# Counting node pairs from the last tile and overlapping the last expert tiles in a GNN layer with a mixture of experts

## Chip, core and metric

One core of a Trainium2 chip. The metric is the device time of one execution in microseconds (us), the median of several runs; less is better. Times inside an execution come from the hardware profiler and are counted from the start of its span.

## The reference, cut to what matters

6,250 nodes with 256 features, 206,250 directed edges sorted by destination, then a top-2 mixture of 8 experts. Everything is float32.

```
v   = layernorm(x)
agg = segment_sum(v[src] * edge_weight, dst)        # 206,250 gathered rows of 256
h   = relu(LN(relu(LN((agg + eps*v) @ w1.T + b1)) @ w2.T + b2))
x1  = x + h
z   = layernorm(x1);  p = softmax(z @ Wr + br);  top 2 of 8 experts, weights normalised
out = x1 + sum_k weight_k * (gelu(LN_e(z) @ W1[e] + b1[e]) @ W2[e] + b2[e])
```

## The kernel before

**Tiles and steps.** The edges are cut into 1,612 steps of 128 edges. In each step GpSimd (POOL) gathers 128 rows by an indirect DMA (L476) into a ring of 16, VectorE (DVE) builds a 128x128 selection matrix (L758, seven steps ahead), and TensorE (PE) multiplies both (L541). Sixteen steps make a window; at its end DVE adds the window's sum to two node tiles in a ring of eight (`agg`, L787). POOL may run up to 12 to 16 steps ahead of PE.

**Pairs.** The 49 node tiles are worked on two at a time: tiles 0 and 1, 2 and 3, ..., 46 and 47 are pairs q = 0 to 23, and tile 48 is left alone as q = 24. A pair's work goes: transposes of `agg` (L557), h0t (L384), first product (L564), norm, second product (L582), x1 (L838), its norm, transposes (L590), router logits (L596), softmax and top 2 on DVE, counts (L601, L602), then the slots of its rows in the eight expert queues (L899). POOL then sends the rows to the queues, two DMAs for each tile (L487). After that DVE works out which full expert tiles of 128 rows exist (`expert_list`, `row_list`), and for the last pair also the queue ends and the number of tiles in use (L939 to L942).

**Expert tiles.** Tile j of at most 105 is loaded by SyncE (SP): its rows `x_in` (L331), 1 MB of up weights (L336, ring of three) and the output bias (L340). PE transposes the rows (L609), ScalarE (ACT) scales them (L417), PE does `up` in two halves (L621), ACT the gelu of each half (L428), PE `down` in two halves (L632), DVE adds bias and weight (L954, L956), and POOL adds the rows to `out` by an indirect DMA (L497). 102 tiles hold rows in this input.

**The order of the work** is written out by hand. Each engine runs its own copy of one schedule in program order: `weave` runs `step(n)` for the edges and after it everything whose due beat is at most n; a beat is one edge step, and after step 1,611 beats only order the work. `Plan` gives pair q a beat (16 steps times the windows that it needs, plus 3, and at least 38 after the pair before), and expert tile j a beat: those of pair q at its beat + 63 and 16.5 apart, four for each pair, and those of the last pair 12 apart. Offsets from these beats are written in each engine's block. Pair 23 has beat 1,603 and pair 24 beat 1,641, so both end after the last edge step. Expert tiles 0 to 87 belong to pairs up to 23; tiles 88 to 97 are written out behind pair 24, and tiles 98 to 104 stand behind a branch each, one after another.

**The end.** When the last list is ready, SP writes nine pad blocks over the ends of the queues (L316, L317), and only then loads the first tile of the last pair.

Of the kernel before, what the change touches and what calls it, by code (L numbers as in the profile page):

```python
# [21 lines left out]
X_RING = 4  # L22
W_RING = 3
FIRST_MOE = 63
MOE_EVERY = 16.5
TAIL_EVERY = 10
# [31 lines left out]
class Plan:  # L58


    def __init__(self, nodes, edges, experts):
# [16 lines left out]
        for i, n in enumerate(self.needs):  # L78
            assert n < AGG or self.after[(n - AGG) // 2] < i
        self.MOE = (ROUTED * nodes + experts * (P - 1)) // P  # L80
        self.SURE = -(-ROUTED * nodes // P)
# [5 lines left out]
        for q in range(self.NQ):  # L87
            for k in range(self.new[q]):
                last = q == self.NQ - 1
                at = self.beat[q] + FIRST_MOE + k * (TAIL_EVERY if last else MOE_EVERY)  # L90
                if self.moe_beat:
                    at = max(at, self.moe_beat[-1] + 12)
                self.pair_of.append(q)
                self.moe_beat.append(at)
                self.tail.append(last)


def gnn_moe(nc, x, src_cols, dst_cols, next_dst_cols, weight_cols, epsilon,
# [17 lines left out]
    with ExitStack() as ctx:  # L116
# [37 lines left out]
        for width in (HC, HC, DC * E, E, E * DC, E * DC, 1, E * FC):  # L154
# [5 lines left out]
        stats, moments = sb("stats", [P, GROUP * 6]), sb("moments", [P, GROUP * 2])  # L160
        rstd, shift = sb("rstd", [P, NT]), sb("shift", [P, NT])
        fall_count, flag = sb("fall_count", [P, 1]), sb("flag", [P, 1])
        unordered = sb("unordered", [P, 1], I32)
        first_f, at_f, ok = sb("first_f", [P, W]), sb("at_f", [P, W]), sb("ok", [P, 3 * W])
        first_i, at_i = sb("first_i", [P, W], I32), sb("at_i", [P, W], I32)
# [30 lines left out]
        xt, bias, y_sb = sb("xt", [P, 2, D]), sb("bias", [P, 2, D]), sb("y_sb", [P, 2, D])  # L196
        hid_t = sb("hid_t", [P, 2, FF])
# [30 lines left out]
            "rows_ready", "second_rows_ready", "logits_ready", "shifted_ready", "exponentials_ready", "choice_ready", "counts_ready", "slots_ready", "tile_list_ready"))  # L228
        s_sent = [sem(f"rows_sent{n}") for n in range(2)]
# [3 lines left out]
        s_bias = [sem(f"bias_loaded{r}") for r in range(2)]  # L233
# [16 lines left out]

        def in_tail(j):
            return j >= plan.SURE

        @block.sync
        def _(sp):
# [38 lines left out]
            def pair(q):  # L294
# [7 lines left out]
                if t + AGG < NT:  # L302
                    yield at + 3
                    n = min(2, NT - (t + AGG))
                    s = (t + AGG) % AGG
# [5 lines left out]
                if q == NQ - 1:  # L311
                    yield at + 39
                    sp.wait_ge(s_list, NQ)
# [5 lines left out]
            def load_slots(j):  # L319
# [6 lines left out]
                if plan.tail[j]:  # L326
                    sp.wait_ge(s_pad_rows, 16 * (E + 1))
# [10 lines left out]
                if j >= 2:  # L338
                    sp.wait_ge(s_ys, j - 1)
# [693 lines left out]
```

## Time and profile before

| what | value |
| --- | --- |
| median of 3 runs | 2648.84 us (2647.74 to 2651.97) |
| profiled execution | 2643.94 us, its span 2642.2 us |
| PE busy | 2039.1 us (77%) |
| POOL busy | 1810.5 us (69%) |
| DVE busy | 1252.1 us (47%) |
| ACT busy | 680.4 us (26%) |
| mean granted TensorE clock | 0.886 |

Busy shares are means over stages with different limits: a start in which x is normalised and stored (to 53 us), the edges with everything else woven in (to some 2,374 us), and the expert tiles that are left (to the end). The stages are read one by one.

### The profile page before, as it was taken

Reading aid. Unit: us, or ns where it says so; the run is one execution under the profiler, and the core shown is the slowest. Engines: PE = TensorE matmul, PEld = TensorE weight load, DVE = VectorE, ACT = ScalarE, POOL = GpSimd, SP = SyncE. Lnnn points to the kernel's source line nnn. Section 1 sums busy time; section 2 is a strip of 40 time slices with the busy share of each in tenths; the row PEclk is TensorE's granted clock in tenths of the full one; section 3 lists DMA queues with packets and bytes.
Section 4 is the critical chain, followed back from the end, with each engine's and each line's share of the span. In section 5 each row is a group of like instructions: output and inputs, shape, how many; then the busy total and the mean of one; then the engine's idle time right before and its main releaser. Section 6 shows DMA issues by size and latency. Waiting matters only on the chain. (4 is left out here: it accounts for less than half of the span.)

```text
span 2642.2 us, 35788 instructions
## 1 busy us (share of the span) xinstructions
PE 2039.1 (77%) x9604; PEld 1567.3 (59%) x9604; DVE 1252.1 (47%) x4402; ACT 680.4 (26%) x1539; POOL 1810.5 (69%) x1817
## 2 busy tenths in 40 slices
PE   1677677788788778787778878878879878876676
PEld 0344344666567667665667667666657656765565
DVE  6344454554464455454455456446356446444100
ACT  5000011232233123132133223223223223315222
POOL 1777777777777777777777777777777777761111
PEclk9786787899899889898889889989889889988899
DMA  8943335555556555546555555555655555553543
GB/s 297 332 117 109 112 112 174 166 151 169 174 149 185 170 159 159 166 128 189 171 160 162 169 166 152 173 173 157 175 150 150 173 180 145 174 150 86 148 136 95
DMA packets 205012, 426.58 MB, mean 161 GB/s; under 512 B 37200, under 2 KB 122960, under 8 KB 204816
## 3 DMA queue, kind: packets, MB, share of 16 engines
q0 software_dynamic: 96768, 237.72, 32.8%
q1 hardware_dynamic: 108048, 186.54, 21.6%
q8 instruction: 88, 1.44, 0.2%
q14 instruction: 108, 0.88, 0.1%
HBM read 377.21 MB, written 46.90 MB: 161 GB/s over the span
## 5 line engine op out<-in xcount | busy, mean ns | idle before, releaser
L476 POOL DMA_INDIRECT gathered<-normed_nodes,src_sb x1612 | 1549.5, 961 | 542.8 <-issue 502.6
L541 PE MATMUL window<-gathered,select 128*128 128x256 f32 x3224 | 1065.4, 445 | 441.3 <-DMA gathered<-normed_nodes,src_sb 363.0
L541 PEld LDWEIGHTS window<-gathered,select 128*128 128x128 f32 x3224 | 616.3, 216 | 758.4 <-issue 479.9
L758 DVE TENSOR_SCALAR select<-const,rel_sb,wgt_sb 128x128 f32<-128x128 f32 x1612 | 544.4, 363 | 947.2 <-PE window L541 915.7
L621 PEld LDWEIGHTS up<-xt,w_now 128*128 128x128 f32 x3264 | 426.8, 206 | 71.8 <-ACT xt L417 40.3
L621 PE MATMUL up<-xt,w_now 128*128 128x128 f32 x3264 | 431.5, 290 | 39.1 <-ACT xt L417 36.2
L632 PE MATMUL down_bank<-w_all,hid_t 128*128 x1632 | 396.1, 388 | 12.8 <-issue 6.6
L632 PEld LDWEIGHTS down_bank<-w_all,hid_t 128*128 128x128 f32 x1632 | 310.6, 193 | 70.6 <-issue 29.8
L428 ACT ACTIVATE hid_t<-up,small 128x128 f32<-128x128 f32 x816 | 232.7, 368 | 378.8 <-PE up L621 376.0
L497 POOL DMA_INDIRECT out<-y_sb,x_in x102 | 164.1, 1609 | 226.2 <-DVE y_sb L956 191.0
L417 ACT ACTIVATE xt<-xt_bank,small 128x128 f32<-128x128 f32 x204 | 82.2, 453 | 738.2 <-issue 714.7
L487 POOL DMA_INDIRECT expert_queues<-rows,slot x98 | 96.3, 983 | 52.1 <-issue 28.6
L428 ACT ACT_TABLE_LOAD x67 | 86.0, 1283 | 163.2 <-PE up L621 149.4
L954 DVE TENSOR_TENSOR y_sb<-down_bank,bias 128x256 f32<-128x256 f32 x102 | 42.7, 418 | 163.8 <-PE down_bank L632 163.3
L564 PE MATMUL node<-w_sb,h0t 128*128 128x512 f32 x196 | 103.0, 608 | 1.6 <-ACT h0t L384 1.6
L582 PE MATMUL node<-w_sb,act1t 128*128 128x256 f32 x392 | 102.2, 384 | 1.6 <-ACT act1t L392 1.6
L787 DVE SCALAR_TENSOR_TENSOR agg<-window,mine,agg 128x256 f32 x101 | 48.9, 484 | 106.5 <-PE window L541 74.3
L378 ACT ACT_TABLE_LOAD x67 | 86.0, 1283 | 1.2
L378 ACT ACTIVATE n_rstd<-n_moments,const 128x2 f32<-128x2 f32 (+1 forms) x100 | 29.5, 295 | 197.3 <-DVE n_moments L806 196.9
L582 PEld LDWEIGHTS node<-w_sb,act1t 128*128 128x128 f32 x392 | 71.4, 190 | 14.2 <-ACT act1t L392 6.2
L384 ACT COPY h0t<-node 128x512 f32<-128x512 f32 (+1 forms) x25 | 14.4, 577 | 224.4 <-PE node L557 224.3
L392 ACT ACTIVATE act1t<-node,small 128x256 f32<-128x256 f32 (+1 forms) x100 | 48.2, 559 | 80.8 <-PE node L574 80.8
(134 smaller groups left out, 1126.8 us busy)
## 6 DMA issues: line engine op xcount, KB each, us to landing
w_now<-expert_w SPq DMA_DIRECT2D x102, 1024.0 KB, 6.9
gathered<-normed_nodes,src_sb POOLq DMA_INDIRECT x1612, 2.8
x_in<-expert_queues SPq DMA_DIRECT2D x102, 129.0 KB, 2.8
bias<-expert_b SPq DMA_DIRECT2D x102, 128.0 KB, 3.4
w_all<-expert_w SPq DMA_DIRECT2D x8, 1024.0 KB, 17.0
w_all<-x SPq DMA_DIRECT2D x7, 896.0 KB, 11.7
normed_nodes<-w_all SPq DMA_DIRECT2D x7, 896.0 KB, 5.9
own_terms<-w_all SPq DMA_DIRECT2D x7, 896.0 KB, 12.6
```

Source lines behind the costliest of these rows:

```text
L378: nc.scalar.activation(n_rstd[:, 0:m], n_moments[:, 1:2 * m:2], ACT.Sqrt, bias=ln_eps).then_inc(s_dev, 1)
L417: ins = nc.scalar.activation(xt[:, j % 2, c * P:(c + 1) * P], xt_bank[:, c * P:(c + 1) * P], ACT.Identity, bias=ln_b_col[:, col], scale=ln ...
L428: ins = nc.scalar.activation(hid_t[:, j % 2, at * P:(at + 1) * P], up_bank[half][:, n * P:(n + 1) * P], ACT.Gelu, bias=up_bias_col[:, bass ...
L476: pool.indirect_dma_start(gathered[:, n % RING, :], None, x_scratch, bass.IndirectOffsetOnAxis(ap=src_sb[:, n:n + 1], axis=0)).then_inc(s_ ...
L487: pool.indirect_dma_start(queue, bass.IndirectOffsetOnAxis(ap=slot[:, r, c, i:i + 1], axis=0), rows[:, r, c, i, :], None).then_inc(s_sent[ ...
L497: pool.indirect_dma_start(out, bass.IndirectOffsetOnAxis(ap=x_in[:, j % X_RING, D:D + 1].bitcast(I32), axis=0), y_sb[:, j % 2, :], None, c ...
L541: nc.tensor.matmul(window[i % 2][:, 0:D], select[:, n % SELS, :], gathered[:, n % RING, :], start=(n % WINDOW == 0), stop=(n + 1 == edge_s ...
L564: ins = nc.tensor.matmul(node[1 - i][:, 0:HID], h0t[:, (i * DC + c) * P:(i * DC + c + 1) * P], w1_sb[:, c * HID:(c + 1) * HID], start=(c = ...
L582: ins = nc.tensor.matmul(node[0][:, i * D:(i + 1) * D], act1t[:, (c * m + i) * P:(c * m + i + 1) * P], w2_sb[:, c * D:(c + 1) * D], start= ...
L621: ins = nc.tensor.matmul(up_bank[half][:, n * P:(n + 1) * P], w1_now[:, of:of + P], xt[:, j % 2, c * P:(c + 1) * P], start=(c == 0), stop= ...
L632: ins = nc.tensor.matmul(down_bank[:, 0:D], hid_t[:, j % 2, c * P:(c + 1) * P], w, start=(c == 0), stop=(c == FC - 1))
L758: dve.tensor_scalar(select[:, n % SELS, :], iota, rel_sb[:, n:n + 1], wgt_sb[:, n:n + 1], ALU.is_equal, ALU.mult).then_inc(s_select, 1)
```

## The change

- **Pairs from the last tile.** Tile 0 is alone as pair 0; the pairs are then 1 and 2, ..., 47 and 48. The ring `agg`, its loads and the columns move by one tile. The beats are 16 times the windows plus 3: pair 23 (tiles 45, 46) gets 1,571 and pair 24 (tiles 47, 48) 1,615.
- **Expert tiles.** A pair's tiles begin 54 beats after it instead of 63. Tiles due after the last edge step (82 and on) are 6 beats apart, in an order of their own: transposes at 0, `up` halves at 3 and 4.5, `down` halves at 11 and 12.5, so that between the `up` of one tile and the next stand the first `down` half of the tile before, the transposes of the next tile, and the second `down` half of the tile before. 102 tiles are written out and three stand behind a branch.
- **Rings.** `x_in` has six slots instead of four, `bias` three instead of two, and the bias load is a task of its own, 17 beats after the tile's other loads. `hid_t` lends its memory to the tables of the start.
- **Queue ends.** The last pair's queue ends are written right behind its slots with a semaphore of their own (`s_ends`), and SP writes the pads at 37 beats, before the list is ready.
- **Start.** The window columns are computed behind the check of the edges' order, from values that are replaced by `low` where the order check fails; a few small DVE instructions more.

```
-X_RING = 4
+X_RING = 6
 W_RING = 3
-FIRST_MOE = 63
+B_RING = 3
+FIRST_MOE = 54
 MOE_EVERY = 16.5
-TAIL_EVERY = 10
+TAIL_EVERY = 6
...
-        self.pairs = [list(range(t, min(t + 2, self.NT))) for t in range(0, self.NT, 2)]
+        self.pairs = [[0]] + [[t, t + 1] for t in range(1, self.NT, 2)]
...
-        self.beat = []
-        for w in self.after:
-            self.beat.append(max([WINDOW * w + 3] + [b + 38 for b in self.beat[-1:]]))
+        self.beat = [min(WINDOW * w, self.ET) + 3 for w in self.after]
...
-        self.SURE = -(-ROUTED * nodes // P)
+        self.SURE = self.MOE - 3
...
-                last = q == self.NQ - 1
-                at = self.beat[q] + FIRST_MOE + k * (TAIL_EVERY if last else MOE_EVERY)
+                at = self.beat[q] + FIRST_MOE
                 if self.moe_beat:
-                    at = max(at, self.moe_beat[-1] + 12)
+                    at = max(at, self.moe_beat[-1] + (TAIL_EVERY if self.moe_beat[-1] >= self.ET else MOE_EVERY if k else 12))
                 self.pair_of.append(q)
                 self.moe_beat.append(at)
-                self.tail.append(last)
+                self.tail.append(at >= self.ET)
...
                 if q == NQ - 1:
-                    yield at + 39
-                    sp.wait_ge(s_list, NQ)
+                    yield at + 37
+                    sp.wait_ge(s_ends, 1)
...
-                if plan.tail[j]:
+                if q == NQ - 1:
                     sp.wait_ge(s_pad_rows, 16 * (E + 1))
...
-                if j >= 2:
-                    sp.wait_ge(s_ys, j - 1)
-                sp.dma_start(bias[:, j % 2, :], expert_b2[...]).then_inc(s_bias[j % 2], 16)
+            def load_bias(j):
+                r = j % B_RING
+                e = sp.value_load(expert_list[0:1, j:j + 1], min_val=0, max_val=E - 1)
+                if j >= B_RING:
+                    sp.wait_ge(s_ys, j - B_RING + 1)
+                sp.dma_start(bias[:, r, :], expert_b2[...]).then_inc(s_bias[r], 16)
...
             def tile_loads(j):
                 yield plan.moe_beat[j] - 14
                 load_slots(j)
+                yield plan.moe_beat[j] + 3
+                load_bias(j)
... ACT
-                yield at - 2 if plan.tail[j] else at + 1
+                yield at + 1
                 scale_rows(j)
-                yield at + 6 if plan.tail[j] else at + 5
+                yield at + 5
                 gelu(j, 0)
-                yield at + 8 if plan.tail[j] else at + 7
+                yield at + 6.5 if plan.tail[j] else at + 7
                 gelu(j, 1)
... POOL
-                yield plan.moe_beat[j] + (21 if plan.tail[j] else 23)
+                yield plan.moe_beat[j] + (15 if plan.tail[j] else 23)
                 add_outputs(j)
... PE
-                yield at - 3 if tail else at
+                yield at
                 turn_rows(j)
-                yield at + 5 if tail else at + 3
+                yield at + 3
                 up(j, 0)
-                yield at + 7 if tail else at + 5
+                yield at + 4.5 if tail else at + 5
                 up(j, 1)
-                yield at + 18 if tail else at + 8
+                yield at + 11 if tail else at + 8
                 down(j, 0, e)
-                yield at + 19 if tail else at + 11
+                yield at + 12.5 if tail else at + 11
                 down(j, 1, e)
... DVE, behind the slots
+                if last:
+                    dve.wait_ge(s_zero, 1)
+                    dve.tensor_copy(pad[:, D:D + 1].bitcast(I32), token_no[:, NT:NT + 1])
+                    dve.tensor_copy(ends[:, :], running[:, :]).then_inc(s_ends, 1)
                 yield at + 38
...
-                yield plan.moe_beat[j] + (20 if plan.tail[j] else 13)
+                yield plan.moe_beat[j] + (14 if plan.tail[j] else 13)
                 take_output(j)
```

## Rows read from the trace of the kernel before

**Rows 1.** The page's slices, POOL alone: busy tenths in 40 slices of the span.
```profile
POOL 1777777777777777777777777777777777761111
```
**Rows 2.** Groups by line, POOL, 300 to 2300 us: count, busy us, mean ns, idle before.
```profile
L476 POOL DMA_INDIRECT gathered<-normed_nodes,src_sb x1377 | 1324.0, 961 | 419.6 <-issue 386.1 <-PE window L541 29.2 <-DMA out<-x_tile 4.3
L497 POOL DMA_INDIRECT out<-y_sb,x_in x77 | 124.6, 1619 | 23.5 <-issue 23.5
L487 POOL DMA_INDIRECT expert_queues<-rows,slot x83 | 81.6, 983 | 27.0 <-issue 24.7 <-DVE slot L899 2.3
```
**Rows 3.** Waits, 300 to 2300 us: us in total, times, longest.
```profile
POOL gathered L476 <- PE window L541: 29.2, 96, 0.3
POOL expert_queues L487 <- DVE slot L899: 2.3, 2, 2.0
```
**Rows 4.** Timeline, pairs 16 and 22: start, length, engine, line, count.
```profile
1736.34 0.17 DVE L899 CAST slot<-slot_f 128x4 int32<-128x4 f32 x1
1738.34 0.98 POOL L487 DMA_INDIRECT expert_queues<-rows,slot  x1 [0.30 <-issue]
...
2303.02 1.89 PE L632 MATMUL down_bank<-w_all,hid_t 128*128 x8
...
2317.95 0.23 DVE L899 CAST slot<-slot_f 128x4 int32<-128x4 f32 x1
2321.00 0.98 POOL L487 DMA_INDIRECT expert_queues<-rows,slot  x1 [0.30 <-issue]
```
**Rows 5.** Timeline, from the last gather over pairs 23 and 24.
```profile
2361.49 0.66 PE L557 MATMUL node<-const,agg 128*128 128x128 f32 x4 [1.67 <-DVEq L789]
...
2364.57 0.95 POOL L476 DMA_INDIRECT gathered<-normed_nodes,src_sb  x1 [0.30 <-issue]
...
2373.82 0.59 PE L541 MATMUL window<-gathered,select 128*128 128x256 f32 x2
...
2404.87 0.17 DVE L899 CAST slot<-slot_f 128x4 int32<-128x4 f32 x1
...
2445.67 0.17 DVE L899 CAST slot<-slot_f 128x2 int32<-128x2 f32 x1
```
**Rows 6.** Timeline, queue ends, an output add, the first tile behind them.
```profile
2452.93 8.68 SPq L316 DMA_DIRECT2D expert_queues<-pad  x8
...
2458.72 1.56 POOL L497 DMA_INDIRECT out<-y_sb,x_in  x1 [3.67 <-DVE y_sb L956]
...
2466.50 0.69 PE L609 MATMUL xt_bank<-const,x_in 128*128 128x128 f32 x2 [9.03 <-DMA x_in<-expert_queues]
2468.01 0.81 ACT L417 ACTIVATE xt<-xt_bank,small 128x128 f32<-128x128 f32 x2 [12.67 <-issue]
...
2470.17 5.83 PE L621 MATMUL up<-xt,w_now 128*128 128x128 f32 x32 [2.98 <-issue]
```
**Rows 7.** Timeline, one steady expert tile of the last stage.
```profile
2557.77 2.05 PE L621 MATMUL up<-xt,w_now 128*128 128x128 f32 x16 [2.52 <-ACT xt L417]
...
2563.11 1.95 PE L621 MATMUL up<-xt,w_now 128*128 128x128 f32 x16
...
2564.90 0.38 PE L609 MATMUL xt_bank<-const,x_in 128*128 128x128 f32 x2
...
2566.94 0.81 ACT L417 ACTIVATE xt<-xt_bank,small 128x128 f32<-128x128 f32 x2
...
2567.80 2.05 PE L621 MATMUL up<-xt,w_now 128*128 128x128 f32 x16 [2.52 <-ACT xt L417]
```
**Rows 8.** Timeline, a tile behind a branch, and the last instruction of POOL.
```profile
2591.48 3.84 PE L621 MATMUL up<-xt,w_now 128*128 128x128 f32 x32 [1.64 <-ACT xt L417]
...
2630.59 1.55 POOL L497 DMA_INDIRECT out<-y_sb,x_in  x1 [8.65 <-DVE y_sb L956]
```
**Rows 9.** Timeline of the start: ACT behind DVE's table instructions.
```profile
30.37 0.30 ACT L364 ACTIVATE rstd<-moments,const 128x7 f32<-128x7 f32 x1 [2.77 <-DVE moments L679]
```
**Rows 10.** The page's costliest groups: ScalarE table loads ahead of L378.
```profile
L378 ACT ACT_TABLE_LOAD x67 | 86.0, 1283 | 1.2
```

More of the change, by code:

```diff
@@ L66, in __init__ @@
         rate = P * -(-edges // nodes)
[L67 removed]
+        self.pairs = [[0]] + [[t, t + 1] for t in range(1, self.NT, 2)]
+        assert self.NT % 2 == 1
         self.NQ = len(self.pairs)
         self.after = [min(self.W, -(-((tiles[-1] + 1) * rate + MARGIN) // per_window)) for tiles in self.pairs]
[L70 to L72 removed]
+        self.beat = [min(WINDOW * w, self.ET) + 3 for w in self.after]
+        assert all(b - a >= 38 for a, b in zip(self.beat, self.beat[1:]))
         self.top = [min(self.NT - 1, (i * per_window + MARGIN) // rate) for i in range(self.W)]
@@ L195, in gnn_moe @@
         x_in = sb("x_in", [P, X_RING, ROW])
-        xt, bias, y_sb = sb("xt", [P, 2, D]), sb("bias", [P, 2, D]), sb("y_sb", [P, 2, D])
-        hid_t = sb("hid_t", [P, 2, FF])
+        xt, bias, y_sb = sb("xt", [P, 2, D]), sb("bias", [P, B_RING, D]), sb("y_sb", [P, 2, D])
         window = [ctx.enter_context(nc.psum_tensor(f"window{n}", [P, 512], F32)) for n in range(2)]
@@ L232, in gnn_moe @@
         s_w1 = [sem(f"up_weights_loaded{r}") for r in range(W_RING)]
-        s_bias = [sem(f"bias_loaded{r}") for r in range(2)]
+        s_bias = [sem(f"bias_loaded{r}") for r in range(B_RING)]
         s_xt, s_xs, s_f1, s_ge, s_f2, s_ys, s_yw, s_added = (sem(n) for n in (
@@ L720, in _ @@
             dve.tensor_scalar(unordered[:, :], flag[:, :], -1.0, 1.0, ALU.mult, ALU.add).then_inc(s_order, 1)
+            chain(dve.tensor_tensor(first_f[:, :], first_f[:, :], low, ALU.subtract))
+            chain(dve.scalar_tensor_tensor(out=first_f[:, :], in0=first_f[:, :], scalar=flag[:, :], in1=low, op0=ALU.mult, op1=ALU.add))
+            chain(dve.tensor_copy(first_i[:, :], first_f[:, :]))
+            chain(dve.tensor_scalar(at_i[:, :], first_i[:, :], P - 1, None, ALU.bitwise_and))
+            chain(dve.tensor_copy(at_f[:, :], at_i[:, :]))
+            dve.tensor_scalar(next_ones[:, :], at_f[:, :], row_no, None, ALU.is_gt)
+            dve.tensor_scalar(mine[:, :], at_f[:, :], row_no, None, ALU.is_le)
+            chain(dve.tensor_scalar(at_i[:, :], first_i[:, :], 7, None, ALU.arith_shift_right))
+            dve.tensor_scalar(first_i[:, :], at_i[:, :], 2, None, ALU.add)
+            chain(dve.tensor_scalar(at_i[:, :], at_i[:, :], 1, None, ALU.add))
+            dve.tensor_scalar(cols[:, 0:W], at_i[:, :], AGG - 1, 8, ALU.bitwise_and, ALU.logical_shift_left)
+            dve.tensor_scalar(cols[:, W:2 * W], first_i[:, :], AGG - 1, 8, ALU.bitwise_and, ALU.logical_shift_left)
             for g in range(3, NG):
@@ L847, in pair @@
                 if q >= 2:
-                    dve.wait_ge(s_sent[r], 16 * ROUTED * 2 * (q // 2))
+                    dve.wait_ge(s_sent[r], 16 * sum(ROUTED * len(plan.pairs[n]) for n in range(r, q, 2)))
                 normalise([rows[:, r, 0, i, 0:D] for i in range(m)], nrm, 3).then_inc(s_rows, 1)
@@ L937, in pair @@
                 if last:
-                    dve.wait_ge(s_zero, 1)
-                    dve.tensor_copy(pad[:, D:D + 1].bitcast(I32), token_no[:, NT:NT + 1])
-                    dve.tensor_copy(ends[:, :], running[:, :])
                     chain(dve.tensor_reduce(total[:, 0:1], full[:, :], AX_X, ALU.add))
@@ L953, in take_output @@
                 y = y_sb[:, j % 2, :]
-                dve.tensor_tensor(y, down_bank[:, 0:D], bias[:, j % 2, :], ALU.add).then_inc(s_ys, 1)
+                dve.tensor_tensor(y, down_bank[:, 0:D], bias[:, j % B_RING, :], ALU.add).then_inc(s_ys, 1)
                 dve.wait_ge(s_ys, j + 1)
```

45 lines of the change are left out of this document (21 added, 24 removed).

## The prediction

> **What bounds the kernel now.** I read the slices first, then POOL's groups, its waits, and the timeline of the last 280 us. The slices show POOL equally busy from the second slice to slice 36 and almost idle in the last four [rows 1]: two stages with different limits. In the first, POOL's instructions follow each other without a hole. Between 300 and 2300 us the busy times 1324.0 + 124.6 + 81.6 and the idle times before them, 419.6 + 23.5 + 27.0, add up to 2000.3 us of 2000 [rows 2], and no wait on PE was longer than 0.3 us, which is the gap that every instruction has [rows 3]. So the edge stage lasts as long as POOL's list: a gather costs 0.96 + 0.30 = 1.26 us, a send 0.98 + 0.33 = 1.31 us, an output add 1.62 + 0.31 = 1.92 us. PE and DVE can be made faster there without any gain; they can only lose, by making POOL wait.
>
> The last stage is another kernel. The last gather goes out at 2364.57 and the last edge matmul at 2373.82. Then two pairs run one after the other, each a chain of small steps over PE, ACT and DVE: pair 23 from 2361.49 to 2405.04 (43.6 us for two tiles) and pair 24 behind it, whose one tile has its slots at 2445.84, another 40.8 us later [rows 5]. Behind them stand the list, nine pads, and a hole in which PE waits for x_in: the pads begin at 2452.93, the first tile of the last pair is turned at 2466.50 and its `up` begins at 2470.17 [rows 6]. After it 13 more tiles follow, 10.03 us apart in the steady part (2557.77 to 2567.80) [rows 7], and the last output add leaves POOL at 2632.14, 10.1 us before the span ends [rows 8].
>
> **Edge stage: POOL's list.** Of the sends, those before the last gather are 92 now (23 pairs of 4) and 90 after (one of 2, 22 of 4). The adds are 80 in both: an add is due 23 beats after its tile, and tile 79 is the last whose add is due by step 1,611 in both plans. That is 2 x 1.31 = 2.6 us less. The start gives back some: ACT waits 2.77 us for DVE where DVE does its small table instructions [rows 9]; two more of them and a longer chain of waits make this about 0.9 us more, bounds 0 (absorbed) and 2. The last gather would go out at 2364.6 - 2.6 + 0.9 = 2362.9.
>
> **Edge stage: does POOL begin to wait?** This is where the change can lose. POOL may send a pair's rows only when DVE has their slots, and it has little to spare: in pair 16 the slots are ready at 1736.51 and the send starts at 1738.34, in pair 22 2318.18 and 2321.00 [rows 4]. Less the gap of 0.3 that is 1.5 and 2.5 us to spare, and two of 83 sends did wait, 2.0 us at most [rows 3]. The change moves the tiles 9 beats earlier against the pairs. The tile that had its `up` at beats 18.5 and 20.5 of the next pair has it now at 9.5 and 11.5 and its `down` at 14.5 and 17.5, around the second product; the next one has both `up` halves (2 x 1.95 us, [rows 7]) between the pair's second transposes (beat 26) and its logits (29), where now one `down` half (1.89 us) stands, and both `down` halves ahead of the counts (35) [rows 4]. In the first crowd PE gets two `up` and two `down` halves, 2 x 1.95 + 2 x 1.89 = 7.7 us, beside steps 10 to 18, where it had none of them before, so x1 and the router may come up to 3 us later against POOL; in the second 3.90 - 1.89 = 2.0 us come in place of what is partly a wait for gathers. Together the slots come 1.5 to 4 us later against 1.5 to 2.5 us to spare: a stall of 0 to 2 us for each pair. Some is given back, since fewer gelus stand between the square roots (fewer table loads of 1.28 us, [rows 10]). I take 0.7 us, nearer to the lower end, since the measured margin covers most of it, and both ends for the range. Pairs 3 to 22 have tiles over them, 20 pairs: 14 us (0 to 40). The last gather: 2376.9.
>
> **The pair that is left.** Only pair 24 stands behind the edges now, pair 23 (beat 1,571) ends inside them. PE has no products of a pair beside the last steps, so the 9.2 us from last gather to last edge matmul shrink to about 4 (the lag minus what those products and half a tile took), and 1.7 us more, as between DVE's sum and L557 [rows 5], start the pair: 2376.9 + 5.8 = 2382.7. Its two tiles took 43.6 us as pair 23, with 2.5 expert tiles beside it. Now 81 to 84 and the `up` of 85 lie in its order, 1.5 more tiles of some 7.9 us of PE each, 12 us; a part fills PE's waits. Bounds 43.6 and 55.6; I take 53, since both the transposes and the counts now stand behind `up` halves. The slots are ready at 2435.7. What is late next is SP: ends 0.3, pads 0.2 later, nine of them 9.2 us (8.68 for eight [rows 6] and 0.5 for the ninth): 2445.3. The list, which came with the pads' values within 7.1 us of the slots (2452.93 - 2445.84), and four sends (4 x 1.31 = 5.2 us and their landing) end before this, so the pads hide them; uncovered, the list would end at 2442.8. From the last pad to the first `up` of tile 86 it is 2470.17 - 2462.1 = 8.1 us [rows 6]: 2453.4.
>
> **The tiles that are left.** 16 tiles (86 to 101) instead of 14, but in another order. Now a cycle of 10.03 us holds 7.5 us of PE: from `up` at 2557.77 to the end of the transposes at 2565.28; the other 2.5 us PE waits for ACT's scaling, which stands behind the second gelu [rows 7]. In the new order both `up` halves go first (3.84 us, [rows 8]), then half a `down` (1.7), the transposes (0.4), and the other half (1.7) covers the scaling: transposes end at 5.9, ACT starts 0.8 later, as behind the transposes that end at 2467.19, and is done after 0.8 at 7.5 [rows 6], PE is done at 7.6. Both limits meet at 7.5 to 7.6; I take 7.7, bounds 7.5 and 10.03 (nothing gained). The weights' ring gives a load two cycles, 15 us, for 1 MB, and an output add has started 3.67 us after the end of the one before, for which it waits, so 5.2 us apart [rows 6], so neither stops it. The first cycle has nothing to cover the scaling, and PE comes out of a wait (its `up` took 5.83 us after one instead of 3.84, [rows 6, 8]): 8.5. `up` of tile 101 begins at 2453.4 + 8.5 + 14 x 7.7 = 2569.7. Behind it `up`, two `down` halves of tile 100 and two of 101 take 3.8 + 3.5 + 3.8 = 11.1, then DVE's two instructions (1.1 us) and the way from POOL's last start to the end of the span, 2642.2 - 2630.59 = 11.6 [rows 8]: a span of 2593.5. That four tiles came out from behind a branch is worth nothing by itself: they ran 10 us apart too.
>
> The other edits (six x_in slots, three biases, the bias load by itself, `hid_t` lent out) cost nothing: SP issues the same transfers, and its waits for DVE's y_sb, in front of the bias load, lie two tiles ahead of need. Without this cover a bias load's landing of some 3 us would come on every tile.
>
> The profiled execution took 2643.94, 1.74 above its span, and lies 4.9 below the median of the runs. So 2593.5 + 1.7 + 4.9 = 2600.
>
> **A rule against the row.** Pair 24 now has gelus of three tiles between its square roots and its exponential, some nine table switches instead of pair 23's six. The row gives 1283 ns for one and 1.2 us of idle time before 67 of them together [rows 10], and that is in the 53 us. The Trainium skill ("ScalarE: Activation LUTs", "What ACT_TABLE_LOAD costs") says that each switch also pays a drain of about 1380 ns. The trace doesn't agree: no idle time of that length stands before them. By the page, taken as an estimate, nine switches would add 12 us.
>
> **Rivals.** (1) The cadence doesn't fall: ACT's scaling waits for the transposes, and its register reads stand in line, so that the loop stays at 10.0 us. For it: two engines meet at 7.5 with nothing to spare. Against: the scaling itself is 0.81 us of a cycle [rows 7]. 14 x 2.3 = 32 us more: 2632. (2) The other side: the sends. If slots come so late that each of the 20 pairs holds POOL x us, the gain of 63 us (2649 - 2586, the sum without a stall) is gone at x = 3.1 and the kernel is slower by over 0.2% from 3.4; with 4.5 it is 2676. For it: 1.5 us to spare. Against: it takes a shift of over 5 us, more than all the PE work that moves into the chain. (3) No stall at all: 2586; this is inside my own range. (4) Pair 24's chain grows beyond 55.6 us, to 65, because every step waits behind another tile's: 2612. (5) Each table switch holds ACT for another 1.4 us, nine times on pair 24's chain: 2612.
>
> **How the numbers follow.** My forecast (last stage as summed, stall 0 to 2) 0.70; (1) 0.13; (2) 0.07; (4) 0.07; (5) 0.03. The range: low end, no stall, a chain of 48 us, 7.5 a cycle: 2600 - 14 - 5 - 3 = 2578, and a little below it for the landing, 2575. High end: stall 2 (+26) gives 2626, (4) and (5) lie inside, (1) just outside; 2630 leaves out (1), (2) and a little more, 0.2. A difference of 0.2% (5 us) is about what a measurement of this kernel can tell from none. Slower is (2) and a part of (1) together with a full stall: 0.08; within 0.2%: 0.03; faster: 0.89.
>
> **What would show it.** In the profile after: last gather near 2377, and the waits of L487 for the slot over 20 pairs some 14 us; one pair between the last gather and the pads, L557 to L899 53 us; pads some 70 us after the last gather; `up` to `up` 7.7 us for 14 tiles, with the wait for ACT gone; 16 tiles behind the pads. I am wrong if POOL's waits in the edge stage exceed 40 us, or if the cadence stays near 10.

## The result and the profile after

The kernel after takes 2631.14 us (median of 4 runs, 2624.23 to 2632.80) against 2648.86 us (2647.74 to 2651.97): a ratio of 0.9926, 95% interval 0.9906 to 0.9947. That is 0.7% faster where 1.8% were forecast, and just above the range (2575 to 2630). Its profiled span is 2630.8 us.

POOL's slices on the page show where the gain is: only three slices at the end are almost idle, where four were [rows 1]; the one ahead of them is half busy.

```profile
POOL 1777777777777777777777777777777777775111
```

POOL's groups from 300 to 2300 us (columns as in [rows 2]) and its waits there (us in total, times, longest) show where the loss is:

```profile
L485 POOL DMA_INDIRECT gathered<-normed_nodes,src_sb x1351 | 1298.6, 961 | 411.7 <-issue 383.4 <-PE window L550 28.3
L506 POOL DMA_INDIRECT out<-y_sb,x_in x76 | 123.9, 1631 | 23.1 <-issue 23.1
L496 POOL DMA_INDIRECT expert_queues<-rows,slot x80 | 78.5, 981 | 64.2 <-DVE slot L912 45.3 <-issue 18.9
```
```profile
POOL expert_queues L496 <- DVE slot L912: 45.3, 18, 4.3
```

26 gathers fewer went out in the same 2000 us than in [rows 2], at the same 961 ns. Two waits for the slots, 2.3 us in all, have become 18 with 45.3 us, one in each of the pairs 5 to 22 [rows 3]. Pair 22, on PE, ACT, DVE and POOL (start, length, engine, line, count, idle before and releaser):

```profile
2259.26 0.58 ACT L393 COPY h0t<-node 128x512 f32<-128x512 f32 x1 [2.53 <-PE node L566]
...
2286.93 0.69 DVE L842 TENSOR_TENSOR second<-node,rows_sb 128x512 f32<-128x512 f32 x1 [2.24 <-PE node L591]
...
2295.88 1.12 PE L599 MATMUL node<-const,normed 128*128 128x128 f32 x4 [3.90 <-DVE normed L826]
...
2296.79 3.62 PE L630 MATMUL up<-xt,w_now 128*128 128x128 f32 x16
...
2301.40 1.95 PE L630 MATMUL up<-xt,w_now 128*128 128x128 f32 x16
...
2303.61 0.95 PE L605 MATMUL node<-small,yt 128*128 128x8 f32 x8
...
2306.28 0.17 DVE L874 TENSOR_TENSOR logits<-node,small 128x16 f32<-128x16 f32 x1
...
2313.79 0.17 DVE L912 CAST slot<-slot_f 128x4 int32<-128x4 f32 x1
2314.24 0.98 POOL L496 DMA_INDIRECT expert_queues<-rows,slot  x1 [1.86 <-DVE slot L912]
```

The send starts 0.28 us behind the slots' end and POOL stood still for 1.86 us; from the start of the cast to the send it is 0.45 us, where it was 3.05 [rows 4]. Both `up` halves stand between the transposes and the logits, as forecast, but the first takes 3.62 us, not 1.95. The windows table (stretch, us, busy us of PE, PEld, DVE, ACT and POOL, granted clock, DMA share, GB/s) tells why:

```profile
2292.00:2296.00 4.00, 0.12 (x1) 0.12 (x2) 3.82 (x13) 0.81 (x3) 3.09 (x4) 0.75 0.48 141
2296.80:2300.40 3.60, 3.60 (x18) 3.60 (x18) 1.81 (x8) 1.39 (x3) 2.69 (x4) 0.50 0.88 278
2301.40:2303.40 2.00, 2.00 (x19) 1.98 (x17) 0.46 (x2) 1.99 (x5) 1.68 (x2) 1.00 1.04 294
```

PE waited 3.90 us for DVE. Behind that wait, over the first `up`, the granted clock was 0.50 of full speed, 1.2 GHz; over the second it was 1.00, 2.4 GHz.

From the last gather to the queue ends there is one pair, as forecast, but it starts late:

```profile
2404.82 0.95 POOL L485 DMA_INDIRECT gathered<-normed_nodes,src_sb  x1 [0.30 <-issue]
...
2408.19 2.40 PE L550 MATMUL window<-gathered,select 128*128 128x256 f32 x10
...
2410.50 0.98 POOL L496 DMA_INDIRECT expert_queues<-rows,slot  x1 [4.74 <-DVE slot L912]
...
2415.74 0.15 DVE L953 CAST expert_list<-exp_f 128x4 int32<-128x4 f32 x1
2417.56 0.48 DVE L800 SCALAR_TENSOR_TENSOR agg<-window,mine,agg 128x256 f32 x1 [1.67 <-issue]
...
2418.55 1.12 PE L566 MATMUL node<-const,agg 128*128 128x128 f32 x4 [3.99 <-DVEq L802]
...
2472.88 0.17 DVE L912 CAST slot<-slot_f 128x4 int32<-128x4 f32 x1
...
2473.94 2.07 SPq L318 DMA_DIRECT2D expert_queues<-pad  x2
...
2482.68 0.43 SPq L319 DMA_DIRECT2D expert_queues<-pad  x1
...
2490.15 0.69 PE L618 MATMUL xt_bank<-const,x_in 128*128 128x128 f32 x2 [10.99 <-DMA x_in<-expert_queues]
...
2494.28 5.98 PE L630 MATMUL up<-xt,w_now 128*128 128x128 f32 x32 [3.44 <-issue]
```

DVE writes pair 23's tile list (to L953) ahead of the last sum of the edges. The last stage then runs at 7.48 us a tile in these rows (7.47 on average), where [rows 7] had 10.03:

```profile
2510.47 3.84 PE L630 MATMUL up<-xt,w_now 128*128 128x128 f32 x32
...
2514.15 1.89 PE L641 MATMUL down_bank<-w_all,hid_t 128*128 x8
...
2515.88 0.38 PE L618 MATMUL xt_bank<-const,x_in 128*128 128x128 f32 x2
2516.10 1.89 PE L641 MATMUL down_bank<-w_all,hid_t 128*128 x8
2517.09 0.81 ACT L426 ACTIVATE xt<-xt_bank,small 128x128 f32<-128x128 f32 x2 [0.94 <-issue]
2517.95 3.84 PE L630 MATMUL up<-xt,w_now 128*128 128x128 f32 x32
```

The second `down` half ends at 2517.99 and the scaling at 2517.90: the two limits meet, as the sum had it. The last instruction of POOL, an output add, starts at 2620.72 and takes 1.54 us. From its start to the span's end it is 10.0 us, where it was 11.6 [rows 8].

### The profile page after: what moved, and what is told of

Same layout as the page of the kernel before. It is cut to its first block, busy times and chain, and to the rows that moved or that the text cites. A ratio compares the mean times of both kernels' runs of the same rounds, so it can differ in the third digit from the quotient of the medians.

```text
span 2630.8 us, 35973 instructions
## 1 busy us (share of the span) xinstructions
PE 2042.6 (78%) x9604; PEld 1611.8 (61%) x9604; DVE 1241.4 (47%) x4406; ACT 651.9 (25%) x1519; POOL 1810.4 (69%) x1817
## 4 chain that ended last, share of the span: by engine, by line
POOL 38%; PE 23%; issue 21%; DMA 11%; DVE 3%; ACT 2%; ACTq 1%; SPq 0%; POOLq 0%; DVEq 0%
POOL gathered L485 32%; DMA gathered<-normed_nodes,src_sb 10%; PE window L550 7%; PE up L630 6%; PE down_bank L641 6%; POOL out L506 4%; POOL expert_queues L496 3%; PE node L591 2%; PE node L573 1%; DVE n_stats L816 0%; DMA w_all<-x 0%; ACT w_all L377 0%; DVE select L770 0%; ACT xt L426 0%; PE node L583 0%
## 5 line engine op out<-in xcount | busy, mean ns | idle before, releaser
L550 PE MATMUL window<-gathered,select 128*128 128x256 f32 x3224 | 1029.4, 437 | 420.1 <-DMA gathered<-normed_nodes,src_sb 400.2
L630 PEld LDWEIGHTS up<-xt,w_now 128*128 128x128 f32 x3264 | 453.7, 219 | 50.1 <-ACT xt L426 37.2
L630 PE MATMUL up<-xt,w_now 128*128 128x128 f32 x3264 | 462.1, 303 | 22.8 <-ACT xt L426 19.3
L641 PE MATMUL down_bank<-w_all,hid_t 128*128 x1632 | 416.9, 402 | 5.3 <-DVE y_sb L968 3.3
L641 PEld LDWEIGHTS down_bank<-w_all,hid_t 128*128 128x128 f32 x1632 | 323.9, 202 | 65.5 <-issue 19.6
L496 POOL DMA_INDIRECT expert_queues<-rows,slot x98 | 96.2, 982 | 75.7 <-DVE slot L912 51.9
L387 ACT ACTIVATE n_rstd<-n_moments,const 128x2 f32<-128x2 f32 (+1 forms) x100 | 29.5, 295 | 397.8 <-DVE n_moments L819 397.6
L599 PE MATMUL node<-const,normed 128*128 128x128 f32 x98 | 26.0, 416 | 90.6 <-DVE normed L826 90.6
L599 PEld LDWEIGHTS node<-const,normed 128*128 128x128 f32 x98 | 17.2, 209 | 99.8 <-DVE normed L826 99.0
## 6 DMA issues: line engine op xcount, KB each, us to landing
own_terms<-w_all SPq DMA_DIRECT2D x7, 896.0 KB, 12.5
```

Source lines behind the costliest of these rows:

```text
L496: pool.indirect_dma_start(queue, bass.IndirectOffsetOnAxis(ap=slot[:, r, c, i:i + 1], axis=0), rows[:, r, c, i, :], None).then_inc(s_sent[ ...
L550: nc.tensor.matmul(window[i % 2][:, 0:D], select[:, n % SELS, :], gathered[:, n % RING, :], start=(n % WINDOW == 0), stop=(n + 1 == edge_s ...
L630: ins = nc.tensor.matmul(up_bank[half][:, n * P:(n + 1) * P], w1_now[:, of:of + P], xt[:, j % 2, c * P:(c + 1) * P], start=(c == 0), stop= ...
L641: ins = nc.tensor.matmul(down_bank[:, 0:D], hid_t[:, j % 2, c * P:(c + 1) * P], w, start=(c == 0), stop=(c == FC - 1))
```

## The experiments

Each ratio is that to the kernel before on the same chip, with its 95% interval. All edits are to the kernel after unless it is said.

**Offset and sends.** The first pair asks whether the earlier tiles make the stall.

```
-FIRST_MOE = 54
+FIRST_MOE = 63
```


> The changed kernel with the expert tiles of a pair 63 beats behind it again instead of 54; everything else as changed. Theory A (the 9 beats make the slots late, and POOL waits for them 2.5 us in each of 19 pairs): POOL's waits for the slot fall from 45 us between 300 and 2300 us to under 5, the last gather comes at about 2361 instead of 2405, one tile more is left behind the edges (+7.5 us), so the time is 2631 - 44 + 8 = about 2595. Rival (the waits come from counting pairs from the last tile or from the rings, not from the 9 beats): waits stay at 45 us and the time is 2631 to 2640.

Measured: 2590.25 us, 0.9782 (0.9763 to 0.9800), 41 us less than with 54. The waits are back where they were:

```profile
POOL expert_queues L496 <- DVE slot L912: 2.6, 2, 1.5
```

The last gather goes out at 2364.18, against a forecast of 2362.9 without stall.

```
-yield at + 42 + 2 * i + c
+yield at + 45 + 2 * i + c
```


> The changed kernel with POOL's sends three beats later in its order (45 to 48 instead of 42 to 45), nothing else. Theory A (slots ready 2.5 us too late for POOL, once in a pair, and nothing else holds POOL): three gathers of 1.25 us go ahead of the send and cover the wait, so waits for the slot fall to about 0, the last gather comes near 2361 and the time is about 2587. Rival (POOL's hole only moves: PE is short of time in the pair, so gathers then wait for free ring places): the waits for the slot become waits for PE and the time stays within 10 us of 2631.

Measured: 2596.19 us, 0.9796 (0.9779 to 0.9813). With 54 kept and only the sends three steps later, POOL waits once, 0.6 us, and the last gather is at 2364.72. (The 6 us more than with 63 lie behind the last gather.) So the loss in the edge stage is the sends' wait for slots, and nothing else that the offset does there.

**Which tile?** Two kernels, one run each, that move one tile of a pair nine beats back, to where 63 had it.

```
+nominal = self.beat[q] + FIRST_MOE + k * MOE_EVERY
+if q < self.NQ - 3:
+    at = nominal + (9 if k == 1 else 0)
```


> The changed kernel with only the second expert tile of each pair up to pair 21 moved 9 beats later (from 70.5 to 79.5 beats behind its pair, out of the next pair's second product), first, third and fourth as changed. Theory A1 (the crowd at the second product makes everything behind it late): the second product's sum stands again some 3 gathers behind its step instead of 6, POOL's waits for the slot between 300 and 2300 us fall from 45 to under 10. Theory A2 (the third tile's up halves between the second transposes and the logits do it): they stay above 35. Tiles two and three come close together in this order, which can add a wait of its own.

Measured: 2621.21 us (one run); waits 36.7 us, 15 times. The same with `k == 2`:

> The changed kernel with only the third expert tile of each pair up to pair 21 moved 9 beats later (from 87 to 96 beats behind its pair, where it was before the change), the others as changed. Theory A1: the waits stay above 30 us, since the second product is as late as before; the 2 us that the third tile puts on the way from the transposes to the logits may come off, 2 of 2.5 us at most. Theory A2: they fall from 45 to under 10 us.

Measured: 2605.19 us (one run); waits 10.9 us, 7 times. The third tile, whose `up` halves stand between transposes and logits, weighs more. That looked like the whole answer, and two edits of that place followed.

```
-yield at + 26       (the second transposes)
+yield at + 26.5
```


> The changed kernel (tiles 54 beats behind) with a pair's second transposes due at 26.5 instead of 26 in PE's order, so that the first up half of the third tile goes ahead of them. Theory C (PE stands 3.9 us for the normed rows in front of these transposes, its clock falls to the lower level, and the up half behind the wait takes 3.6 us instead of 1.95 on the way to the logits): the up half now fills the wait, the way from the copied transposes to the logits falls from 9.2 to about 6 us, POOL's waits for the slot between 300 and 2300 us fall from 45 to under 10, and the time is near 2595. Rival (only the amount of PE work ahead of the logits counts, the clock and the empty wait do not): the same work stands ahead of the logits, waits stay above 35 us and the time within 10 us of 2631.

Measured: 2642.19 us, 0.9984 (0.9972 to 0.9995): slower than after, with 52.7 us of waits in 18. The expected gain did not come, because the wait moved. The `up` now stands first, waits for ACT's scaling, and is again slow:

```profile
2306.11 3.78 PE L630 MATMUL up<-xt,w_now 128*128 128x128 f32 x16 [4.29 <-ACT xt L426]
...
2310.29 0.60 PE L599 MATMUL node<-const,normed 128*128 128x128 f32 x4
```

The transposes start at 2310.29, behind the slow `up`; from x1 to the copy of `yt` it is 8.5 us instead of 4.6 (medians over pairs 5 to 22).

```
+    at = nominal + (3.5 if k == 2 else 0)
```


> The kernel after with one edit: the third tile of each pair lies 3.5 beats later than in the kernel after (until pair 21), so that both its up halves stand just behind the next pair's logits (beat 29) instead of between the second transposes (26) and the logits; the second tile stays. Theory P (the place is what costs: whatever stands between transposes and logits runs at the low clock behind a wait of PE and is paid by the slots in full): 3.5 beats do what 9 beats did with this tile, about 2605 us (2598 to 2612), from transposes to logits some 5 us again, waits for the slot 11 us between 300 and 2300. Rival N (the nearness of 7.7 us of PE work to the chain costs, wherever it stands): the counts at beat 35 are held up instead, most of the stall stays, 2618 us or more.

Measured: 2627.79 us, 0.9906 (0.9886 to 0.9926), 40.8 us of waits in 16. Theory P as I wrote it is wrong: transposes to logits take 5.3 us again, and nearly the whole stall stays. Moving all tiles by four beats does what moving this one does not:

```
-FIRST_MOE = 54
+FIRST_MOE = 58
```


> The kernel after with FIRST_MOE 58 in place of 54. Both tiles move 4 beats, so the third tile's up halves stand at beats 30 and 32, behind the logits, and the second tile's at 13.5 and 15.5. Theory P: the stall falls to some 5 us, 2595 us (2588 to 2602), near the 2590 of the kernel with 63. Rival N: the cost grows evenly with the offset between 63 (2590) and 54 (2631), so four ninths of it are gone at 58: 2613 us.

Measured: 2598.51 us, 0.9790 (0.9773 to 0.9807), 7.9 us of waits in 5. With the sends at 45 in addition:

> The kernel after with FIRST_MOE 58 and the sends due at pair + 45 instead of 42. If the slots are late by less than the margin at 58, the later sends gain nothing and cost the last pair some 3 us behind gathers that are gone: 2590 to 2597 us, the same as with 58 alone within what can be measured. If a stall of 10 us or more is left at 58, it goes away here: 10 us or more faster than with 58 alone.

Measured: 2600.19 us, 0.9798 (0.9781 to 0.9816): the same, as expected.

**The offset alone.** One line of the kernel before, with its old pairs and its old last stage:

```
-FIRST_MOE = 63
+FIRST_MOE = 54
```


> The kernel before with one edit, FIRST_MOE 54 in place of 63: the offset alone, without the new pairs, the new order of the last stage or the early pads. Theory O (the offset alone makes the stall, whatever the pairs are): in the edge stage it costs what it costs in the new kernel, some 2.1 us for each of 20 pairs, about 41 us; the last stage keeps its order: 2690 us (2680 to 2700). Rival: the stall needs the other edits (another placing of the pairs against the edge steps, three biases, six slots of x_in): no stall, 2649 us, or a little less since nothing else moves.

Measured: 2684.44 us, 1.0128 (1.0112 to 1.0144), 36 us slower than before:

```profile
POOL expert_queues L487 <- DVE slot L899: 49.2, 19, 4.3
```

The stall is the offset's and needs none of the other edits.

**Where do the sizes come from?** I then counted each pair from POOL's gather of its step 20, the last that the second product (due up to step 18, copied about step 20) can wait for. Medians over pairs 5 to 22, worked out from each trace's timeline, in us; "POOL" is the gather of step 42 plus 1.26, when POOL would reach the first send; "stall" is the mean distance of two pairs' first steps less the 96.2 us of before.

```
kernel                    g20>second  second>slots  g20>slots  g20>POOL  stall
before (63)                   3.7        27.4         31.2      33.3     0
63                            3.0        27.8         31.0      33.2    -0.1
after (54)                    6.5        26.8         33.1      31.3     2.1
before with 54                6.2        26.6         33.2      31.2     2.1
54, sends at 45               6.4        26.9         33.3      31.2     0.0
54, second tile 9 later       2.9        28.7         32.7      31.2     1.6
54, third tile 9 later        7.0        23.8         30.8      31.4     0.4
54, third tile 3.5 later      8.5        24.3         32.7      31.3     1.6
54, transposes at 26.5        6.2        27.1         33.4      31.7     2.6
58                            6.0        23.5         29.8      31.3     0.3
```

In each row the stall is about what the slots come behind POOL (some tenths more where only some pairs wait; with the sends at 45 POOL is 3 x 1.26 = 3.8 us later than the column says). From before to after two things happen. The slots come 1.9 us later: 2.8 us up to the second product (the first crowd of the prediction), less 0.6 behind it (medians, which need not add up). And POOL comes 2.0 us earlier. The adds stand 23 beats behind their tiles. Before, those at beats 22 and 38.5 of a pair stood between steps 20 and 42; now they stand at 13 and 29.5, and the first of the two is ahead of gather 20. The rows of POOL in pair 22 show it, from gather 20 to the first send. Before:

```profile
2287.66 0.95 POOL L476 DMA_INDIRECT gathered<-normed_nodes,src_sb  x1 [0.30 <-issue]
...
2291.41 1.62 POOL L497 DMA_INDIRECT out<-y_sb,x_in  x1 [0.30 <-issue]
...
2315.28 1.62 POOL L497 DMA_INDIRECT out<-y_sb,x_in  x1 [0.30 <-issue]
```

and after, with one add up to the send at 2314.24:

```profile
2280.98 0.94 POOL L485 DMA_INDIRECT gathered<-normed_nodes,src_sb  x1 [0.30 <-issue]
...
2295.69 1.62 POOL L506 DMA_INDIRECT out<-y_sb,x_in  x1 [0.30 <-issue]
```

With 2.1 to spare before, 1.9 and 2.0 make a stall of 1.8; 2.1 was measured, 43 us over 20 pairs. The two crowds on PE can't be charged one by one: with the second tile moved back the 2.8 us at the second product are gone, but the way behind it grows by 1.9 us (28.7), while the third tile moved back takes 3 us off that way (23.8). Moving the third tile by only 3.5 beats takes the logits forward but makes the second product 2 us later. Four runs test the half that concerns the adds. The first expectation says that an add slid behind the sends; that is wrong, since the add at 46 stood at 55 with 63. What the first run does is put a second add back into the stretch, at 41.5.

```
-yield plan.moe_beat[j] + (15 if plan.tail[j] else 23)
+yield plan.moe_beat[j] + (15 if plan.tail[j] else 18.5)
```


> The kernel after with one edit: an output add is due 18.5 beats behind its tile instead of 23 (outside the last stage), so that the third tile's add stands at pair + 41.5, ahead of the sends at 42, and not behind them. PE, DVE and ACT keep their order. Theory S (the stall is the lateness of the slots against POOL's own arrival at the sends, and the add of 1.9 us that slid behind the sends makes POOL arrive earlier): the slots keep their lateness, POOL comes 1.9 us later, the waits for the slot fall from 2.5 us per pair to some 0.6, and some 35 us of the stall go: 2597 us (2590 to 2605), unless POOL now waits for y_sb in front of the adds. Rival L (the slots' lateness alone makes the stall; POOL's list is as long as before, whatever its order): 2631 us.

Measured: 2683.19 us, 1.0151 (1.0130 to 1.0172): the exception named in the expectation. The waits for the slot went, and a larger one came:

```profile
POOL out L506 <- DVE y_sb L970: 103.2, 50, 5.0
...
POOL expert_queues L496 <- DVE slot L912: 4.0, 2, 2.7
```

```
 FIRST_MOE = 63, and
+yield plan.moe_beat[j] + (15 if plan.tail[j] else 27.5)
```


> The kernel after with FIRST_MOE 63 and the output adds due 27.5 beats behind their tiles, so that with 63 too only two adds stand between a pair's first step and its sends (at 12 and 27). Theory S: the 2.3 us from slot to send fall to some 0.4, POOL is just about to wait in every pair, the time stays near that of 63 alone, 2590 to 2600 us, with 0 to 10 us of waits for the slot. Rival L: the distance from slot to send stays 2.3 us in most pairs and no wait is added.

Measured: 2594.43 us, 0.9800 (0.9787 to 0.9813). Slots 30.5 and POOL 31.3 us behind gather 20; from slots to send 0.8 us instead of 2.3, 9 waits with 7.7 us. Here the second tile's add does slide behind the sends, from 38.5 to 43, and takes its 1.9 us from what POOL has to spare: one add fewer between gather 20 and the sends is enough for that, without any other change; this is shown.

The same 27.5 with 54, so that the fourth tile's add stands behind the pair's first step:

> The kernel after (FIRST_MOE 54) with one edit: an output add is due 27.5 beats behind its tile instead of 23 (outside the last stage). The fourth tile's add moves from just ahead of the next pair's first step (beat -1.5) to behind it (beat 3); PE, DVE and ACT keep their order. Theory S (the stall is the slots' lateness against POOL's own arrival, and that depends on how many adds stand between a pair's first step and its sends: three with 63 and here, two in the kernel after): POOL comes to the sends 1.9 us later against the pair, 0.2 to 0.6 us of stall are left of 2.1, and the time is 2595 to 2608 us, with 5 to 15 us of waits for the slot between 300 and 2300. Rival L (the lateness of 2.8 us alone makes the stall): 2631 us, with 45 us of waits.

Measured: 2633.13 us, 0.9950 (0.9936 to 0.9964), 49.8 us of waits. Theory S fails in this form: slots 33.1, POOL 31.2, as in the kernel after. The adds now stand at 3, 17.5 and 34, so there is still one between gather 20 and the sends. That the ones ahead of gather 20 delay POOL and the chain alike, since PE waits for the gathers, is my reading; these medians agree with it.

```
+(15 if plan.tail[j] else 32 if plan.pair_of[j] < NQ - 3 else 23)
```


> The kernel after (FIRST_MOE 54) with one edit: until pair 21 an output add is due 32 beats behind its tile instead of 23, so that the adds stand where they stood in the kernel before (7.5, 22 and 38.5 behind a pair's first step) though the tiles lie 9 beats earlier. Theory S2 (the stall is the slots' lateness against POOL, both counted from gather 20; an add ahead of that gather delays both, one behind it only POOL): POOL's way from gather 20 to the sends is 33.2 us again instead of 31.3, the slots stay at 33.1, the stall falls from 2.1 us per pair to about 0.2, and the time is 2590 to 2600 us with 3 to 12 us of waits for the slot. Rival L (the place of the adds is worth nothing, the lateness of the slots is all): 2631 us, 45 us or more of waits.

Measured: 2615.38 us, 0.9888 (0.9872 to 0.9904); runs from 2604.17 to 2618.27, the profiled one the fastest.

```profile
POOL expert_queues L496 <- DVE slot L912: 18.3, 14, 3.1
```

POOL's way is 33.6 us again and the waits fall from 45.3 to 18.3 us, but the slots come at 33.8, 0.7 us later than after, and 0.8 us of stall per pair is left: less of a gain than expected. This is the test of the adds for the kernel after: with the tiles where they are, the adds alone give back 10 us by the ratios and 16 by the medians. The same with 58 and 28 beats:

> The kernel after with FIRST_MOE 58 and the output adds due 28 beats behind their tiles until pair 21, so that two of them stand between gather 20 and the sends (22 and 38.5). Theory S2: slots 29.8 us after gather 20 as with 58 alone, POOL there after 33.2 instead of 31.3, 3.4 us from slot to send, no waits; the 8 us of waits of 58 alone go: 2587 to 2595 us, no slower than 63. Rival L: as with 58 alone, 2593 to 2599 us, with 8 us of waits.

Measured: 2601.67 us, 0.9840 (0.9818 to 0.9861), slower than 58 alone, with 18.0 us of waits. POOL's way is 33.2 as expected, but the slots come 33.8 us behind gather 20 instead of 29.8. Only adds had moved. Of the growth, 3.4 us lie between the copy of the transposes and the logits (7.0 for 3.6). Why the chain grows by 4 us there stays open, and with it how far the two terms can be changed one by one.

**The last stage.** With 63 and the last tiles in the order and 12 beats apart as in the kernel before:

```
 FIRST_MOE = 63, and
-TAIL_EVERY = 6
+TAIL_EVERY = 12
-yield at + 3 / 4.5 / 11 / 12.5      (up halves, down halves, tail)
+yield at + 5 / 7 / 18 / 19          (first transposes at - 3)
```


> Tiles 63 beats behind (2590 us) and, for the tiles behind the last edge step, the old offsets of all engines and 12 beats between tiles. Theory (the new order is worth 10.03 - 7.47 = 2.56 us for each of the 14 tiles behind the first two of the last pair): 36 us slower, 2626; a little less if pair 24's chain gets shorter with fewer tiles beside it. Rival (the gain of the change is the pair that ends inside the edges; the order hardly matters): within 10 us of 2590.

Measured: 2636.65 us, 0.9958 (0.9942 to 0.9974), 46 us slower than 63. Its `up` halves are 10.03 us apart again (2606.82 and 2616.85), 2.56 more than 7.47. For the 16 tiles behind the pads that is 15 steps, 38 us. The edit gives the slow order to the last tiles of pair 23 too, which had it not in the kernel before: one of them is turned only at 2447.66, behind the pads' issue (17 tiles instead of 16), while pair 24's chain from L566 to the slots' end is shorter with fewer tiles beside it (43.8 us instead of 54.1). So the 46 us are the price of this edit, and 38 of them that of the order as such.

```
 FIRST_MOE = 63, and
-yield at + 42 + 2 * i + c
+yield at + (36 if q == NQ - 1 else 42) + 2 * i + c
```


> Tiles 63 beats behind (2590 us) and the last pair's four sends 6 beats earlier in POOL's order, ahead of the output adds of tiles 83 and 84 in front of which they stood ready for 9.6 us. Theory (the first tile of the last pair waits for its rows, and these for the sends): the sends start 0.3 us behind the slots, the first tile is turned when the pads are out, 6 to 8 us earlier, 2583. Rival (the pads of SP set this moment anyhow): within 2 us of 2590. Against it: the adds come later and could hold y_sb.

Measured: 2590.99 us, 0.9789 (0.9776 to 0.9802): no gain over 63. From the pads' start to the load of x_in it is 13.4 us instead of 17.2, and the first tile of the last pair is turned 3.7 us sooner behind the slots. But from there to the fourth tile's transposes it takes 28.2 us instead of 24.8, so that the gain is lost again; why, stays open. In that execution the last gather also went out 6 us later (2370.39 for 2364.18), which the edit doesn't touch; the two runs next to it, with the old tail and with late pads, have the same (2370.0).

```
 FIRST_MOE = 63, and
-yield at + 37; sp.wait_ge(s_ends, 1)
+yield at + 39; sp.wait_ge(s_list, NQ)
```


> Tiles 63 beats behind (2590 us) and the pads behind the tile list again instead of behind the queue ends. Theory (sends come later than the pads in this kernel, so the pads have some 5 us to spare): 0 to 3 us slower. Rival (pads are the last thing the first tile waits for): 6 us slower, 2596.

Measured: 2603.59 us, 0.9829 (0.9813 to 0.9846), 13 us slower than 63. The pads begin 7.4 us behind the start of the slots' cast (2437.50 and 2444.89) instead of 1.0 (2426.81 and 2427.85). But the first tile is turned 23.1 us behind the slots' end (2460.72) where it was 20.3 (2447.27): only 2.8 us of the 6.4 arrive there, and another 2.8 us are lost up to the fourth tile. Of the 16.3 us between the two profiled spans, 10.7 are there before the slots are ready (5.8 at the last gather, the rest in pair 24), where this edit does nothing. So filling the ends beside the list is worth 3 to 6 us by these profiles, and the rest of the 13 us is not shown to come from the pads.

The best version is the kernel after with FIRST_MOE 63: 2590.25 us, 1.6% faster than after and 2.2% than before.

## Why the prediction missed

The sign was right, the size was not. Against the sum of 2593.5 the span has 37.3 us more:

| Step | forecast | measured | off |
|---|---|---|---|
| last gather | 2376.9 | 2404.8 | +27.9 |
| to pair 24's L566 | 5.8 | 13.7 | +7.9 |
| its chain, to the slots' end | 53 | 54.5 | +1.5 |
| the pads | 9.6 | 10.1 | +0.5 |
| to the next `up` | 8.1 | 11.2 | +3.1 |
| 15 tiles, `up` to `up` | 116.3 | 113.4 | -2.9 |
| to the span's end | 23.8 | 23.2 | -0.6 |

**The step that failed** is "a stall of 0 to 2 us for each pair", of which 0.7 was taken: 14 us. It was 2.1 us for each of 20 pairs, 43 us, just beyond its upper end; and POOL's waits, 45.3 us, passed the 40 us that the prediction itself names as its sign of being wrong. Where the crowding would be, and that the slots' wait would be its price, was right: 63 alone gives back 41 us, later sends 35. Two parts of the term were wrong. The lateness was in its bounds (1.9 us from gather 20, of "1.5 to 4"), but all of it arose up to the second product; the "2.0 us" between the transposes and the logits did not come on top, as the way behind the second product took 26.8 us for 27.4. And the spare 1.5 to 2.5 us was taken from [rows 4] as a fixed quantity. It is the distance between two moving things, and the change moves POOL as well: the adds follow their tiles, and one of them leaves the stretch between gather 20 and the sends, at its front (from 22 to 13). The prediction counted the adds (80 in both) and not their places. The choice of 0.7 inside the bounds "since the measured margin covers most of it" rested on that. How the 43 us divide between the later slots and the earlier POOL is not settled: adds alone gave back 10 to 16 us, and the run with 58 and 28 beats shows that one term can move the other. "2 x 1.95" for the `up` halves missed as well: the first took 3.62 us behind PE's wait. A row of before showed such a case, 5.83 instead of 3.84 [rows 6], and I used it for the last stage only.

**The start of pair 24.** 5.8 us had no price for pair 23's list, which DVE writes first, and pair 23's own slots came late (its send waited 4.74 us). With 63, which has no stall, it is 8.7 us (2364.18 to 2372.90), and 9.9 in the run with earlier last sends. So 4 to 5 of the 7.9 us go with the stall, and the rest was missing in the sum.

**The other terms.** The chain of 53 us came out at 54.5, the cadence of 7.7 at 7.47, on the two limits named. The way from the pads to `up` was 3.1 us longer; x_in landed later, with PE idle for 10.99 us. The start and the two fewer sends hold to 1.3 us by the run with 63 (2364.18 for 2362.9). To the span's end the 11.6 us from POOL's last start, taken over from [rows 8], were 10.0. Without the stall term the sum gave 2586, and the run with 63, which has none, 2590.

**The rivals.** (1), a cadence that stays at 10, is out. (2) was the right mechanism at two thirds of its break-even of 3.1 us. (3), no stall, did not come, nor did (4), 65 us for the chain. (5) did not come either: between gelus and square roots of pair 24 ACT shows

```profile
2445.54 1.28 ACT L437 ACT_TABLE_LOAD   x1 [0.55 <-issue]
2446.84 1.14 ACT L437 ACTIVATE hid_t<-up,small 128x128 f32<-128x128 f32 x4
2447.99 1.28 ACT L387 ACT_TABLE_LOAD   x1
2449.29 0.30 ACT L387 ACTIVATE n_rstd<-n_moments,const 128x2 f32<-128x2 f32 x1
```

The load at 2447.99 starts 0.01 us behind the gelu and the next function 0.02 us behind the load. The trace doesn't agree with the drain of about 1380 ns that the Trainium skill ("ScalarE: Activation LUTs", "What ACT_TABLE_LOAD costs") puts beside each load.

## What to carry to other kernels

When a measured margin is to cover a delay, ask what moves each of its two ends; in a list woven by due times every item that follows the moved work (here the output adds) changes the other engine's arrival too. A change of several parts should be costed with each part's own sign: here taking the new last stage away cost 46 us, and one constant beside it took 41 of the gain back. And where a chain crosses a wait of TensorE, look for what stands right behind the wait: here a group of 16 matmuls took 3.62 us there instead of 1.95. Moving it was no cure by itself, as the run with the transposes at 26.5 shows.

## What the runs showed of the hardware

Behind waits of 3.90 and 4.29 us PE's first `up` half took 3.62 and 3.78 us where it takes 1.95 otherwise, with a granted clock of 0.50 (1.2 GHz). In the kernel before such a slow half existed in pair 22 too, 3.76 us at 2315.56 with a granted clock of 0.50, behind gaps of PE of 1.2 us at most (PE busy for 2.15 of the 4.5 us from 2311.0). It stood behind the counts, where the slots did not wait for it. The order of the work decided who paid for it.
